# Scaled head masks, a semaphore for gamma, half of the combining on TensorE, and a one-sum row table in the last FFN

**Trace summary.** The page is one execution under the profiler, slowest core; times in us unless marked ns, Lnnn a source line. Parts: engine busy times, 40 slices in busy tenths (PEclk is TensorE's granted clock), DMA queues, the critical chain, the costliest instruction groups (busy, mean ns, idle before and its releaser), DMA issues.

```text
span 448.6 us, 7531 instructions
## 1 busy us (share of the span) xinstructions
PE 365.6 (82%) x2330; PEld 320.9 (72%) x2330; DVE 219.7 (49%) x668; ACT 158.5 (35%) x539; POOL 169.6 (38%) x173
## 2 busy tenths in 40 slices
PE   8099996769999999999999900854299999999990
PEld 6048874558988889999999700624198999999980
DVE  1577996764588876444444449575301010101013
ACT  1039994453232333333333210443052424233320
POOL 4060000037777775444444400000545555555110
PEclk9679998959999999999999965875589999999996
DMA  7999990115999999999800092001599999999504
GB/s 238 379 318 265 262 240 21 48 37 165 292 305 297 295 304 299 293 298 283 232 29 33 35 373 94 0 2 47 212 362 373 344 326 328 316 315 303 208 1 141
DMA packets 45493, 97.70 MB, mean 218 GB/s; under 512 B 8932, under 2 KB 28355, under 8 KB 41102
## 3 DMA queue, kind: packets, MB, share of 16 engines
q1 hardware_dynamic: 32370, 50.68, 38.5%
q0 software_dynamic: 10736, 43.49, 28.7%
q10 hardware_dynamic: 2348, 3.05, 1.9%
HBM read 86.01 MB, written 16.27 MB: 228 GB/s over the span
## 4 chain that ended last, share of the span: by engine, by line
PE 64%; DVE 16%; DMA 9%; issue 4%; ACT 3%; POOL 1%; ACTq 1%; SPq 1%; POOLq 0%; DVEq 0%
PE bank L746 19%; PE bank L752 12%; PE bank L957 11%; PE bank L967 11%; DMA pool<-rows,tok 3%; DVE pool L1084 3%; DVE h L1250 2%; PE bank L680 2%; DMA rel_sb<-rel 2%; DMA wall<-y 2%; PE bank L717 2%; PE bank L652 2%; PE bank L811 1%; DVE stats L996 1%; DVE pool L1136 1%
## 5 line engine op out<-in xcount | busy, mean ns | idle before, releaser
L746 PE MATMUL bank<-xTs_all,wall 128*128 (+1 forms) x768 | 96.9, 276 | 0.7 <-issue 0.7
L746 PEld LDWEIGHTS bank<-xTs_all,wall 128*128 128x128 f32 x768 | 93.4, 192 | 4.1 <-issue 2.3
L438 POOL DMA_INDIRECT y<-yb,row x64 | 64.0, 1000 | 53.0 <-DVE yb L1194 43.8
L752 PE MATMUL bank<-wall,hid 128*128 128x256 f32 x256 | 65.8, 380 | 0.4 <-DVE yb L1194 0.4
L433 POOL DMA_INDIRECT pool<-rows,tok x32 | 32.7, 1021 | 75.4 <-DVE tok L1158 65.9
L639 ACT ACTIVATE pool<-bank,b1j 128x128 f32<-128x128 f32 x120 | 34.1, 368 | 65.7 <-PE bank L957 65.4
L957 PE MATMUL bank<-pool,wall 128*128 128x128 f32 x480 | 57.3, 278 | 0.0
L957 PEld LDWEIGHTS bank<-pool,wall 128*128 128x128 f32 x480 | 56.2, 196 | 0.1
L577 ACT ACTIVATE pool<-bank 64x128 f32<-64x128 f32 x68 | 18.2, 268 | 105.7 <-PE bank L746 105.7
L967 PE MATMUL bank<-wall,pool 128*128 128x256 f32 x240 | 54.1, 379 | 0.0
L1391 DVE SCALAR_TENSOR_TENSOR pool<-bank,pool 128x256 f32<-128x256 f32 x15 | 6.4, 425 | 89.3 <-PE bank L967 89.3
(11 more groups left out here) (218 smaller groups left out, 462.5 us busy)
## 6 DMA issues: line engine op xcount, KB each, us to landing
wall<-gate_up SPq DMA_DIRECT2D x64, 384.0 KB
wall<-down SPq DMA_DIRECT2D x64, 96.0 KB
y<-pool SPq DMA_DIRECT2D x1, 4096.0 KB, 18.4
wall<-down SPq DMA_DIRECT2D x64, 64.0 KB
wall<-down SPq DMA_DIRECT2D x64, 32.0 KB
pool<-y SPq DMA_DIRECT2D x2, 1024.0 KB, 12.3
rows<-a ACTq DMA_DIRECT2D x2, 512.0 KB, 2.9
y<-yb,row POOLq DMA_INDIRECT x64, 6.3
```

Source lines behind the costliest of these rows:

```text
L438: pool_e.indirect_dma_start(y0, bass.IndirectOffsetOnAxis(row0[:, e:e + 1], 0), yb[:, e % YB, :], None, bounds_check=T * K0 - 1, oob_is_er ...
L746: ins = nc.tensor.matmul(ps[bank][:, tile(m)], gu[:, lo:lo + P], xT[k], start=(k == 0), stop=(k == KD - 1))
L752: ins = nc.tensor.matmul(ps[bank][:, 0:D], hid[:, u, tile(k)], dn[:, k * D:(k + 1) * D], start=(k == 0), stop=(k == 1))
```

**Starting point.**

| what | before |
|---|---|
| time, median of 3 runs | 451.09 us (450.17 to 451.36) |
| time of the profiled execution | 450.36 us |
| its span | 448.6 us |
| TensorE busy | 365.6 us (82%) |
| VectorE busy | 219.7 us (49%) |
| ScalarE busy | 158.5 us (35%) |
| GpSimd busy | 169.6 us (38%) |
| chain that ended last, by engine | PE 64%, DVE 16%, DMA 9%, issue 4%, ACT 3% |

**Task.**

```python
out = (h - mu) * jax.lax.rsqrt(var + EPS) * gamma                # embedding
att = jnp.einsum('blhd,bmhd->blmh', q, k) * scale                # 16 heads of 16
att = jax.nn.softmax(att, axis=2)
opt = jnp.einsum('blmh,blhd->blhd', att, v).reshape(b, l, d)
...
y = jnp.einsum('ecf,efd->ecd', h, w_down).reshape(E * C, -1)     # 64 experts
contrib = y[safe] * (flat_w * valid.astype(flat_w.dtype))[:, None]
routed = jax.ops.segment_sum(contrib, tok, num_segments=T)       # 8 rows per token
...
```

**Modification.**

- Gamma's load counts on a semaphore of its own; the first subtraction waits for that alone, and the waits for the other four tables come before their own first uses.
- The head masks hold the attention's scale, so the exponential has none, and the maximum is written negated by the reduction itself.
- After the first FFN, rows 0, 1, 4 and 5 of each token are added by VectorE, rows 2, 3, 6 and 7 by TensorE as products with diagonal matrices that ScalarE writes (16 of 128x128); VectorE adds that sum. All four tiles are loaded in halves. Four products without use stand ahead of it (`keep_clock` twice).
- In the last FFN the one-hot product is on the tile's number and the row in it, so that its sum is the row table; the second product, the multiplications by masks and a reduction are gone. The gathered tokens have six buffers in place of three, three gathers are issued ahead of the second weight load, the first tile's first product no longer stands behind the second tile's transposes, and two products without use stand ahead of it.
- The semaphores of the shared expert and of the 64 experts are joined (not shown below), with the same work in the same order.

```diff
-    c[:, C_HEAD:C_HEAD + 8] = p // HD == np.arange(8)[None, :]
+    c[:, C_HEAD:C_HEAD + 8] = ATT_SCALE * (p // HD == np.arange(8)[None, :])
...
-        xg1 = at(0, 3, D)
+        xg1 = wall[:, 6 * W1 + K0 * D:6 * W1 + (K0 + XG1) * D].rearrange("p (j d) -> p j d", j=XG1)
...
-        adds = [(i, k) for _, i, k in sorted((K0 // 2 * i + k, i, k) for i in range(NT) for k in range(K0))]
-
+        BY_VECTOR, BY_TENSOR = (0, 1, 4, 5), (2, 3, 6, 7)
+        adds = [(0, 0), (0, 1), (0, 4), (0, 5)]
+        for i in range(1, NT):
+            adds += [(i, 0), (i, 1), (i - 1, K0), (i, 4), (i, 5)]
+        adds += [(NT - 1, K0)]
...
+        def diag(i, n):
+
+            return xTs_all[:, (i * len(BY_TENSOR) + n) * P:(i * len(BY_TENSOR) + n + 1) * P]
...
-            for i, k, n, there in ((0, 0, K0 // 2, take_half_in), (0, K0 // 2, K0 // 2, take_in[0]),
-                                   *((i, 0, K0, take_in[i]) for i in range(1, NT))):
+            for i in range(NT):
                 if i == 3:
                     sp.wait_ge(wt_ready, 1)
-                sp.dma_start(acc_in[i][:, k:k + n, :],
-                             y0[i * P * K0:(i + 1) * P * K0, :].rearrange("(p k) d -> p k d", k=K0)[:, k:k + n, :]).then_inc(there, 16)
+                for half in range(2):
+                    ks = slice(half * K0 // 2, (half + 1) * K0 // 2)
+                    sp.dma_start(acc_in[i][:, ks, :], y0[i * P * K0:(i + 1) * P * K0, :].rearrange("(p k) d -> p k d", k=K0)[:, ks, :]
+                                 ).then_inc((take_half_in, take_in)[half][i], 16)
...
             def gather1(j):
-                if j >= 3:
-                    pool_e.wait_ge(g_xT, j - 2)
-                pool_e.indirect_dma_start(xg1[:, j % 3, :], None, rows1, bass.IndirectOffsetOnAxis(tok1[:, j:j + 1], 0),
-                                          bounds_check=T - 1, oob_is_err=False).then_inc(g_in[j % 3], 16)
+                if j >= XG1:
+                    pool_e.wait_ge(g_xT, j - XG1 + 1)
+                pool_e.indirect_dma_start(xg1[:, j % XG1, :], None, rows1, bass.IndirectOffsetOnAxis(tok1[:, j:j + 1], 0),
+                                          bounds_check=T - 1, oob_is_err=False).then_inc(g_in[j % XG1], 16)
...
-            gather1(0)
+            for j in range(3):
+                gather1(j)
+            load_w1(1)
             load_w2(0)
-            gather1(1)
-            load_w1(1)
-            gather1(2)
+            gather1(3)
+            load_w1(2)
             load_w2(1)
-            load_w1(2)
+            gather1(4)
             pool_e.wait_ge(rows1_to_ready, 1)
             for j in range(TILES1):
+                if j + 5 < TILES1:
+                    gather1(j + 5)
                 if j + 3 < TILES1:
                     load_w1(j + 3)
-                    gather1(j + 3)
                 if j + 2 < TILES1:
                     load_w2(j + 2)
...
-            act.dma_start(gamma_bc[:, :], gamma.partition_broadcast(P)).then_inc(con_in, 16)
+            act.dma_start(gamma_bc[:, :], gamma.partition_broadcast(P)).then_inc(gamma_in, 16)
...
-                    nc.scalar.activation(scores, scores, ACT.Exp, scale=ATT_SCALE, bias=nmx[:, n:n + 1],
+                    nc.scalar.activation(scores, scores, ACT.Exp, bias=nmx[:, n:n + 1],
...
+            act.wait_ge(wt_ready, 1)
+            for i in range(NT):
+                for n, k in enumerate(BY_TENSOR):
+                    nc.scalar.activation(diag(i, n), ident, ACT.Copy, scale=wt8[:, i, k:k + 1]).then_inc(diag_ready, 1)
...
+            pe.wait_ge(con_in, 16 * 4)
...
-            pe.wait_ge(con_in, 16 * 5)
...
+            def combine(i):
+                for half in range(2):
+                    pe.wait_ge(diag_ready, len(BY_TENSOR) * i + 2 * half + 2)
+                    pe.wait_ge((take_half_in, take_in)[half][i], 16)
+                    for n in range(2 * half, 2 * half + 2):
+                        ins = nc.tensor.matmul(ps[4 + i][:, 0:D], diag(i, n), acc_in[i][:, BY_TENSOR[n], :],
+                                               start=(n == 0), stop=(n == len(BY_TENSOR) - 1))
+                ins.then_inc(comb_mm, 1)
+
+            keep_clock(7)
+            keep_clock(7)
+            pe.wait_ge(s_res, NT)
+            for i in range(NT):
+                combine(i)
...
-                    ins = nc.tensor.matmul(ps[6][:, 0:CB], oneA1[:, i, k, :], rhsB1[:, part, i, k, :],
+                    ins = nc.tensor.matmul(ps[3][:, 0:CB], oneA1[:, i, k, :], rhsB1[:, part, i, k, :],
                                            start=(n + part == 0), stop=(n == NT * K1 - 1 and part == 1))
             ins.then_inc(disp1_mm, 1)
-            pe.wait_ge(mid1_ready, 1)
-            nc.tensor.matmul(ps[7][:, 0:16 * CB], con[:, C_EXP1:C_EXP1 + P], mid1.rearrange("p a b -> p (a b)"),
-                             start=True, stop=True).then_inc(slot1_mm, 1)
...
+            keep_clock(6)
             turn_x1(0, 0)
+            first_mm(0, 0)
             turn_x1(1, 1)
-            first_mm(0, 0)
...
-            dve.wait_ge(con_in, 16 * 5)
+            dve.wait_ge(gamma_in, 16)
...
+            dve.wait_ge(con_in, 16 * 4)
...
-                link(V.tensor_reduce(mx[:, n:n + 2], ps[bank][:, :].rearrange("p (a b) -> p a b", a=2), AX_X, ALU.max))
-                V.tensor_scalar(nmx[:, n:n + 2], mx[:, n:n + 2], -ATT_SCALE, None, ALU.mult).then_inc(max_done, 1)
+                V.tensor_reduce(nmx[:, n:n + 2], ps[bank][:, :].rearrange("p (a b) -> p a b", a=2), AX_X, ALU.max,
+                                negate=True).then_inc(max_done, 1)
...
-            for i, k in adds:
-                if (i, k) == (0, 0):
-                    dve.wait_ge(take_half_in, 16)
-                elif (i, k) == (0, K0 // 2) or k == 0:
-                    dve.wait_ge(take_in[i], 16)
+            dve.wait_ge(bias_out, 16 * 2)
+
+            def weighted(i, k):
                 if k:
-                    dve.wait_ge(h2_ready, added(i, k - 1))
+                    dve.wait_ge(h2_ready, added(i, BY_VECTOR[BY_VECTOR.index(k) - 1]))
                 V.scalar_tensor_tensor(h[:, i, :], acc_in[i][:, k, :], wt8[:, i, k:k + 1], h[:, i, :],
                                        ALU.mult, ALU.add).then_inc(h2_ready, 1)
 
-                if i == NT - 1 and k >= K0 - NT:
-                    t = k - (K0 - NT)
-                    dve.wait_ge(h2_ready, added(t, K0 - 1))
-                    ins = stats_of(t, h[:, t, :])
-
-
-            link(ins)
+            def half_weighted(i, half):
+                dve.wait_ge((take_half_in, take_in)[half][i], 16)
+                weighted(i, BY_VECTOR[2 * half])
+                weighted(i, BY_VECTOR[2 * half + 1])
+
+            def combined(i):
+                dve.wait_ge(comb_mm, i + 1)
+                dve.wait_ge(h2_ready, added(i, BY_VECTOR[-1]))
+                V.tensor_tensor(h[:, i, :], ps[4 + i][:, 0:D], h[:, i, :], ALU.add).then_inc(h2_ready, 1)
+
+            half_weighted(0, 0)
+            half_weighted(0, 1)
+            for i in range(1, NT):
+                half_weighted(i, 0)
+                combined(i - 1)
+                half_weighted(i, 1)
+                dve.wait_ge(h2_ready, added(i - 1, K0))
+                stats_of(i - 1, h[:, i - 1, :])
+            combined(NT - 1)
+            dve.wait_ge(h2_ready, added(NT - 1, K0))
+            link(stats_of(NT - 1, h[:, NT - 1, :]))
...
-            V.tensor_scalar(low_digit[:, :], adr_i[:, :], CB - 1, None, ALU.bitwise_and)
-            link(V.tensor_scalar(high_digit[:, :], adr_i[:, :], 4, None, ALU.logical_shift_right))
+            V.tensor_scalar(tile_digit[:, :], adr_i[:, :], 7, None, ALU.logical_shift_right)
+            link(V.tensor_scalar(row_digit[:, :], adr_i[:, :], P - 1, None, ALU.bitwise_and))
             V.tensor_tensor(oneB1.rearrange("p i k s -> p (i k) s"), spread(con[:, C_IOTA16:C_IOTA16 + CB], 1, NT * K1),
-                            spread(low_digit[:, :], 2, CB), ALU.is_equal)
+                            spread(tile_digit[:, :], 2, CB), ALU.is_equal)
             link(V.tensor_tensor(oneA1.rearrange("p i k s -> p (i k) s"), spread(con[:, C_ROW128:C_ROW128 + P], 1, NT * K1),
-                                 spread(high_digit[:, :], 2, P), ALU.is_equal))
+                                 spread(row_digit[:, :], 2, P), ALU.is_equal))
 
             for k in range(K1):
                 V.tensor_scalar(rhsB1[:, 0, :, k, :], oneB1[:, :, k, :], con[:, C_ROW1 + k:C_ROW1 + k + 1], None, ALU.mult)
             V.tensor_tensor(rhsB1[:, 1, :, :, :].rearrange("p i k s -> p i (k s)"), oneB1.rearrange("p i k s -> p i (k s)"),
                             spread(con[:, C_TILE1:C_TILE1 + NT], 2, K1 * CB), ALU.mult).then_inc(hot1_ready, 1)
-            dve.wait_ge(disp1_mm, 1)
-            V.tensor_tensor(mid1, spread(ps[6][:, 0:CB], 1, 16), spread(con[:, C_TILE:C_TILE + 16], 2, CB),
-                            ALU.mult).then_inc(mid1_ready, 1)
-
```

(71 more changed lines are left out.)

102 lines of the change are left out of this document (47 added, 55 removed).

**After the run.** Change in run time: -2.8%.

| | before | changed |
|---|---|---|
| time, median of 4 runs each | 451.23 us (450.17 to 453.00) | 438.80 us (437.01 to 440.34) |
| ratio | | 0.9719, 95% interval 0.9670 to 0.9768 |
| profiled execution | 450.36 us | 438.42 us |
| its span | 448.6 us | 436.6 us |
| granted TensorE clock, mean | 0.901 | 0.917 |

What follows compares the result with a forecast made beforehand. TensorE was taken to bound the two expert stages, left as they are, with gains in the serial stretches around them: 4.0 + 0.5 + 4.9 + 3.3 = 12.7 us, with some clock 13.3, so 437.8 us, range 434.5 to 441.0.

Steps and rivals of the forecast that it cites:

- Start: VectorE's first use of gamma: with its own semaphore the 4.0 us wait goes, and everything behind moves up 4.0 us.
- Attention: First attention: 32 negations of about 0.17 us leave VectorE, but TensorE's nearly full stretch limits the gain to 0.5 us.
- Combining: After the first FFN: half the additions go to TensorE, the last landing takes over at about 271.5, saving 4.9 us.
- Last FFN: Last FFN's first product: smaller row table, earlier weight load, no wait for the second gather; 323.0 for 326.3, 3.3 us.
- Warming: Products without use, named after the last FFN's term: they may give up to 1 us.
- The slower way: Last FFN: early gathers and six buffers starve the weights, 15 tiles pace at 8.2 us, giving 453 us; slower 0.02.

**Why the prediction held, and which of its terms did not.**

The prediction was 437.8 us (434.5 to 441.0), the changed kernel took 438.80 us, and 451.23 before. The direction and the places were right. Between the two traces the terms were off by up to 0.9 us, in the kernels with one part alone by up to 1.9 us, and one error balanced another. That the sum came within 1 us is in part luck.

**The main cause.** The gain is the sum of four cuts in the stretches outside the 64 experts, and the largest is the split of the combining. Before, VectorE worked on for 7.1 us after the last rows had landed; with half the rows added by TensorE, 2.2 us were left. The last rows landed 0.9 us later, and the stretch fell from 22.25 to 18.21 us. With this part alone it was 18.15 us and the kernel ran at a ratio of 0.9856 (0.9803 to 0.9910). Alone, gamma's semaphore gave 0.9954, the scaled masks with the negating reduction 0.9965, the last FFN's part 0.9925; the four multiply to 0.9703 against 0.9719 for the whole. The expert stage, 152.6 us of TensorE's work, moved as it was (152.9).

**Start, predicted 4.0 us for everything behind it.** Gamma's wait went from 4.02 us to none and its use came 3.77 us earlier. TensorE's projections behind it also ran faster (8.42 us for 9.26), so the first score was 4.55 us earlier. The term is right for that trace, but it is not a constant: in four executions with the shared semaphore gamma's first use came between 14.27 and 16.95 us, and in four with its own between 12.14 and 12.43. The step that failed is that all of it reaches the end. With this part alone the kernel was 2.1 us faster (0.8 to 3.4). In its trace a lead of 4.4 us held up to the combining, and 1.6 us of it were left at the end (span 447.0 for 448.6): from the chunked attention's variances to the third tile of the last FFN it took 40.87 us in place of 39.00, with a first product that ran longer at a low clock and a gather that landed later behind a weight load. Two other traces with that last FFN took 39.73 and 39.85 us there, so the kernel before was quick in its trace, and how much the earlier start itself costs stays open. The Trainium skill, in "DMA: Bandwidth & Descriptors", section "Why a DMA increments its semaphore by 16 and not by 1", says that only the full count means that all data has landed; by that rule a wait for five loads on one semaphore ends with the last of them. The trace agrees: the wait ended with the table of relative positions, which has nothing to do with gamma.

**Attention, predicted 0.5 us.** Measured 1.2 us: the stretch from the first score to the last projection fell from 39.46 to 38.26 us, and to 38.45 us with this part alone. The step that failed was to take TensorE's "no idle ahead of them" for a full engine. Its busy time in the stretch was 35.77 of 39.46 us. The chain of waits had VectorE's reductions and negations on it for two fifths of the time. Afterwards the chain there is TensorE's scores.

**Combining, predicted 4.9 us.** Measured 4.04 us. That the last landing takes over was right: in the changed kernel each of VectorE's pairs of additions behind the second tile starts 0.02 to 0.04 us after its half has landed. What was off is when the last rows land and what follows. The prediction had the last landing 14.2 us after the first issue and 3.2 us of work behind it; measured are 16.05 and 2.16 us. It took the profile page's 12.3 us to landing for the last load, but that is the median of two loads, and the last of the kernel before took 13.3 us and landed 15.1 us after the first issue. In the changed kernel the eighth half was issued 3.6 us after the first and took 12.45 us. Before, there were five loads, as the first tile came in halves, and the last was issued 1.8 us after the first. Whether whole tiles would have landed sooner than halves was not run. The prediction also counted 26 additions after the second tile's landing; 27 of the 32 are there. With two rows on VectorE and six on TensorE the last half landed at 16.4 us and 2.68 us of work followed, because TensorE's passes ended later: the stretch grew to 19.12 us. A further shift of rows from VectorE to TensorE could not bring the end below the last landing.

**Last FFN, predicted 3.3 us.** The first product came 3.43 us sooner relative to the stage before it, as summed. Between the two traces the third tile's then came 1.08 us late: the first product ran 5.60 us where the steady time is 3.6, and moving the second tile's transposes behind it exposed 0.6 us of transposes and copy. Eight traces show that most of this is not the change: from the first product to the third tile's it took 12.67 to 14.36 us in four traces with the old last FFN, the kernel before having the shortest, and 13.59 to 14.22 us in four with the new. Over both stretches the means are 39.9 and 36.8 us, a gain of 3.1 us, and the kernel with this part alone was 3.4 us faster by its ratio (1.8 to 5.0). The term held.

**Warming, up to 1 us.** It gives nothing that the runs can show: without all six products the kernel took 438.41 us, and the first product of the last FFN 5.64 us in place of 5.60. The Trainium skill ("TensorE: Matmul & The Clock Gate", section "Part 1: The HAM clock gate") says that "the default state is throttled, and activity releases the throttle". Here two products that kept TensorE busy for 3.76 us saw a granted clock of 0.50, which is the level of 1.2 GHz, up to their end, and it was still 0.50 in the 3.47 us of waiting behind them. The measurement decides: in the changed kernel this activity did not release it, and it was released within the real product, whose mean was 0.66. In the trace with the last FFN's part alone the same two products were followed by a mean of 0.90 over 3.83 us in which TensorE was idle, and the real product behind that wait had 0.61 and took 6.07 us. In the combining, the four products kept the mean of the whole stretch at 0.91 in place of 0.81, but behind the second tile's landing it was 0.80 with them and 0.82 without.

**The slower way, predicted at 453 us.** Three early gathers did not starve the weights: from the third tile's first product to the last product the last FFN took 97.41 us, as before.

**What to carry to other kernels.**

Look for a wait that ends with data the instruction doesn't read: one semaphore for several loads makes the first user wait for the last load, by an amount that differs from run to run. When an engine consumes what loads bring, put its starts beside the landings: an engine that shows no wait can still start each piece just as its data lands, and then less work on it gives nothing. Take the landing of the last load, not the median of all. An engine whose instructions show no idle ahead of them can still be held up by another (here for 1.2 of 39.5 us), so read its busy time against the stretch and the chain of waits first. And before a loss between two traces is put down to a change, look at the same stretch in other traces of the same code: here one stretch of 13 us differed by 1.7 us among four of them.

**What was not expected of the hardware.**

- The landing of the shared constant loads differs between executions: gamma's first use at 14.27, 15.95, 16.36 and 16.95 us behind the shared semaphore.
- A fully occupied TensorE stayed at a granted clock of 0.50 for 3.76 us ahead of the last FFN. In the combining, four such products kept the mean at 0.91 in place of 0.81, and the stretch was no shorter.
- The first product of the last FFN took 4.76, 5.47, 5.81 and 4.97 us in four traces with the old last FFN and 6.07, 5.60, 5.64 and 5.45 us in four with the new, with and without warming. The granted clock over it was 0.75, 0.65, 0.61 and 0.72, then 0.61, 0.66, 0.66 and 0.68: within each four, a lower mean goes with a longer product. What decides when the clock rises within it stays open.
